# Row maxima of attention scores: high halves only, two key chunks in two row tiles, one maximum over 1024 columns

**Trace summary.** How to read it: one execution, slowest core, us unless ns; L and a number is a source line. 1 busy time by engine, 2 the same in 40 slices (tenths; PEclk the granted TensorE clock), 3 DMA queues, 4 the chain that set the end, 5 groups by cost and what they waited for, 6 DMA issues and landing times.

```text
span 2175.8 us, 25110 instructions
## 1 busy us (share of the span) xinstructions
PE 1842.5 (85%) x7189; PEld 925.7 (43%) x7189; DVE 1421.0 (65%) x2516; ACT 745.3 (34%) x872; POOL 345.8 (16%) x371
## 2 busy tenths in 40 slices
PE   1549999999989999999899999999999999337774
PEld 0224444444544444444444444445444444313332
DVE  4866777776676767766777777666655563327775
ACT  0013333334433333344433333444343334113332
POOL 2600000000006000000050000000510000247776
PEclk9768999999999999999999999999999999568998
DMA  7010000100001001000000000000000000012230
GB/s 238 1 39 0 1 1 0 39 1 1 8 14 37 5 0 39 1 1 1 21 23 6 0 0 0 1 1 20 16 6 0 0 0 1 31 55 61 69 83 21
DMA packets 33164, 45.80 MB, mean 21 GB/s; under 512 B 19836, under 2 KB 21329, under 8 KB 31528
## 3 DMA queue, kind: packets, MB, share of 16 engines
q1 hardware_dynamic: 17796, 25.10, 4.2%
q0 software_dynamic: 10240, 8.80, 1.4%
q10 hardware_dynamic: 5028, 10.66, 1.3%
HBM read 20.91 MB, written 30.74 MB: 24 GB/s over the span
## 4 chain that ended last, share of the span: by engine, by line
PE 60%; DVE 24%; issue 9%; POOL 2%; ACT 2%; SPq 1%; DVEq 1%; DMA 1%; POOLq 0%; ACTq 0%
PE ps_o L658 17%; PE ps_a L574 12%; PE ps_s L754 8%; PE ps_s L755 8%; DVE mx L1184 6%; DVE h L1174 3%; PE ps_a L580 3%; PE ps_o L840 2%; PE ps_m L670 1%; PE ps_m L613 1%; PE ps_s L831 1%; PE ps_m L666 1%; POOL slots_x L495 1%; PE ps_a L820 1%; DVE ln_q L1088 1%
## 5 line engine op out<-in xcount | busy, mean ns | idle before, releaser
L948 ACT ACTIVATE p<-ps_s 128x1024 f32<-128x1024 f32 x512 | 523.7, 1023 | 999.6 <-PE ps_s L755 999.4
L1184 DVE TENSOR_REDUCE mx<-ps_a 128x1 f32<-128x512 f32 x1024 | 685.1, 688 | 241.3 <-PE ps_a L574 232.5
L658 PE MATMUL ps_o<-p,xs 128*64 128x512 f32 x2048 | 555.7, 622 | 0.0
L574 PE MATMUL ps_a<-kh,q 128*128 128x512 f32 x1024 | 439.0, 451 | 68.8 <-DVE mx L1184 49.9
L755 PE MATMUL ps_s<-q,kl 128*128 128x512 f32 x1024 | 405.8, 401 | 3.3
L754 PE MATMUL ps_s<-q,kh 128*128 128x512 f32 x960 | 404.2, 421 | 0.0
L574 PEld LDWEIGHTS ps_a<-kh,q 128*128 128x128 f32 x1024 | 185.0, 191 | 383.2 <-DVE mx L1184 294.3
L754 PEld LDWEIGHTS ps_s<-q,kh 128*128 128x128 f32 x960 | 182.6, 190 | 181.8 <-issue 98.3
L509 POOL COPY xw_now<-xw 128x780 f32 x16 | 13.4, 838 | 1375.1 <-DVE put_at L1288 1313.3
L755 PEld LDWEIGHTS ps_s<-q,kl 128*128 128x128 f32 x1024 | 193.1, 191 | 50.0 <-DVE q L1194 15.9
L658 PEld LDWEIGHTS ps_o<-p,xs 128*64 128x64 f32 x2048 | 102.0, 135 | 175.5 <-issue 165.8
(11 more groups left out here) (180 smaller groups left out, 1469.6 us busy)
## 6 DMA issues: line engine op xcount, KB each, us to landing
slots_x<-h ACTq DMA_DIRECT2D x16, 650.0 KB, 8.3
xhl<-slots_x SPq DMA_DIRECT2D x40, 260.0 KB, 2.7
xh<-in_x SPq DMA_DIRECT2D x8, 528.0 KB, 6.8
xc<-in_x SPq DMA_DIRECT2D x8, 512.0 KB, 8.5
out<-h SPq DMA_DIRECT2D x4, 1024.0 KB, 3.9
out<-p,add_at POOLq DMA_INDIRECT x160, 2.2
slots_x<-xw_now,put_now POOLq DMA_INDIRECT x96, 2.2
xs<-in_L_ffn_w SPq DMA_DIRECT2D x24, 64.0 KB
```

Source lines behind the costliest of these rows:

```text
L574: pe.matmul(ps_a[:, p % 2, :], q1[:, par, qt * P:(qt + 1) * P], kh[:, kc * 512:(kc + 1) * 512], start=True, stop=True).then_inc(a_full, 1)
L658: mm = pe.matmul(ps_o[D * i:D * (i + 1), :], xs[:, 2 * j + i, :], p32[:, j % R32, i * 512:(i + 1) * 512], start=(j == 0), stop=(j == STEPS ...
L948: act.activation(p32[:, j % R32, :], ps_s[:, 2 * (j % 2):2 * (j % 2) + 2, :], ACT.Exp, scale=SCALE).then_inc(p_ready, 1)
L1184: dve.tensor_reduce(mx[:, a % QT, a // QT:a // QT + 1], ps_a[:, p % 2, :], AX.X, ALU.max).then_inc(a_used, 1)
```

**Timings so far.**

| what | value |
|---|---|
| time, median of 3 | 2177.31 us |
| profiled execution, time | 2177.54 us |
| profiled execution, span | 2175.8 us |
| PE busy | 1842.5 us (85%) |
| DVE busy | 1421.0 us (65%) |
| ACT busy | 745.3 us (34%) |
| POOL busy | 345.8 us (16%) |
| mean granted TensorE clock | 0.941 |
| chain that ended last, by engine | PE 60%, DVE 24%, issue 9% |

**Computes.**

```python
def _L0_attn_ref(src, Wq, bq, Wk, bk, Wv, bv, Wo, bo):     # src: (4, 4096, 64)
    q = src @ Wq.T + bq
    k = src @ Wk.T + bk
    v = src @ Wv.T + bv
    row_mask = (q[:, :, 0] != 0) & (k[:, :, 0] != 0)
    mask = row_mask[:, :, None]
    scores = jnp.einsum('bid,bjd->bij', q, k) * (1.0 / math.sqrt(D))
    scores = jnp.where(mask, scores, jnp.float32(-1000000000.0))
    prob = jax.nn.softmax(scores, axis=-1)
    prob = jnp.where(mask, prob, 0.0)
    out = jnp.einsum('bij,bjd->bid', prob, v)
    return out @ Wo.T + bo
```

**Modification.** The weights of the maximum products become `qd`, a copy of the high half of q in both halves of the partitions, written by one more ScalarE activation per group. An entry `A` takes the place of two entries `a`: two products of 64 rows each, one with key chunk 2n on partitions 0 to 63 and one with chunk 2n+1 on partitions 64 to 127, into the two banks of `ps_a`. Both banks have to be free before the first of the two starts. One VectorE operation then reduces both banks, 1024 columns, to two numbers per row. The low half of q no longer enters the maximum; the scores themselves are computed as before. The table RING is written anew with 16 `A` for 32 `a` in each group, and a step with two or more entries makes the first one behind its first two score products and all others at its end.

```diff
-    PLAIN = ["", "", "", "aaa", "aaa", "aa", "a", "aaa", "aaa", "aaa", "aaa", "aaa", "aaa", "aaa", "aa", "", ""]
+    PLAIN = ["", "", "A", "A", "AA", "A", "A", "AA", "A", "A", "AA", "A", "A", "A", "A", "", ""]
     RING = {
         "plain": PLAIN, "last": [""] * 17,
-        "norm": ["", "", "", "", "aaa", "aa", "aaa", "aaaa", "aaaa", "aaaa", "", "aaaa", "aaaa", "", "aaaa", "", ""],
-        "root": ["", "", "", "aaaa", "aaaa", "a", "a", "aaaa", "aaaa", "", "aa", "", "aaaa", "aaaa", "aaaa", "", ""],
-        "taps": ["", "", "tt", "tt", "ttaa", "aaaa", "", "taa", "aaaa", "taa", "aaaa", "taaa", "aaaa", "aaa", "aaaa", "", ""],
-        "keys": ["", "", "k", "a", "aak", "a", "a", "aaa", "k", "aaak", "aaak", "aaaa", "aak", "aaa", "ka", "aaak", "aaaaa"],
-        "logits": ["", "", "", "", "aaal", "aaal", "aaal", "aaal", "aaaal", "aaaal", "aaaal", "aaaal", "aaaa", "", "", "", "c"],
+        "norm": ["", "", "", "", "A", "A", "AA", "AA", "AA", "AA", "", "AA", "AA", "", "AA", "", ""],
+        "root": ["", "", "", "AA", "AA", "A", "A", "AA", "AA", "", "A", "", "AA", "AA", "A", "", ""],
+        "taps": ["", "", "tt", "t", "tA", "tA", "A", "tA", "A", "tA", "tA", "AA", "AA", "tAA", "AA", "A", ""],
+        "keys": ["", "", "k", "", "kA", "A", "A", "A", "k", "k", "AAk", "AAk", "AA", "AAk", "", "k", "AAAA"],
+        "logits": ["", "", "", "A", "Al", "AAl", "Al", "AAl", "Al", "AAl", "AAl", "AAl", "AA", "", "", "", "c"],
     }
...
+        qd = sb("qd", [P, 2, GQ], F32R)
...
-            def a_product(base, p, par, a):
-
-                ring_free(base, p)
-                qt, kc = a % QT, a // QT
-                pe.matmul(ps_a[:, p % 2, :], q1[:, par, qt * P:(qt + 1) * P], kh[:, kc * 512:(kc + 1) * 512],
-                          start=True, stop=True).then_inc(a_full, 1)
+            def a_products(base, p, par, a):
+
+                qt, pair = a % QT, a // QT
+                for half in range(2):
+                    ring_free(base, p + half)
+                for half in range(2):
+                    rows = slice(D * half, D * (half + 1))
+                    kc = 2 * pair + half
+                    pe.matmul(ps_a[:, (p + half) % 2, :], qd[rows, par, qt * P:(qt + 1) * P],
+                              kh[rows, kc * 512:(kc + 1) * 512], start=True, stop=True).then_inc(a_full, 1)
...
-                        if i < len(here):
-                            p, what, n = here[i]
+                        if i == 0 and len(here) >= 2:
+                            p, what, n = here.pop(0)
                             ring(im, g, par, kind, base, p, what, n)
-                    for p, what, n in here[4:]:
+                    for p, what, n in here:
                         ring(im, g, par, kind, base, p, what, n)
...
                 act.activation(q2[0:D, par, :], ps_m[0:D, :], ACT.Identity, bias=bq2[0:D, :])
+                act.activation(qd[:, par, :], ps_m[:], ACT.Identity, bias=bq2[:])
                 act.activation(q1[:, par, :], ps_m[:], ACT.Identity, bias=bq2[:]).then_inc(qh_ready, 1)
...
             def reduce_a(base, p, a):
-                dve.wait_ge(a_full, base + p + 1)
-                dve.tensor_reduce(mx[:, a % QT, a // QT:a // QT + 1], ps_a[:, p % 2, :], AX.X, ALU.max).then_inc(a_used, 1)
+                dve.wait_ge(a_full, base + p + 2)
+                dve.tensor_reduce(mx[:, a % QT, 2 * (a // QT):2 * (a // QT) + 2], ps_a[:], AX.X, ALU.max).then_inc(a_used, 2)
```

More of the change, by code:

```diff
@@ L311, in wait_apart, with places_of @@
             eng.sem_inc(waits[eng.engine], 1)
+        def places_of(entries_so_far):
+            return len(entries_so_far) + entries_so_far.count("A")
         TAP_ENTRIES = PCH * TAPS
@@ L315, in tower @@
         START = TAP_ENTRIES + KEY_ENTRIES
-        START_K = [TAP_ENTRIES + (0 if c == 0 else 1 + (c - 1) * (QT + 1)) for c in range(KC)]
-        START_A = [TAP_ENTRIES + min(2 + c * (QT + 1), KEY_ENTRIES - QT) for c in range(KC)]
-        count = {kind: len("".join(RING[kind])) for kind in RING}
+        START_K = [TAP_ENTRIES + c % 2 + (0 if c < 2 else 2 + (c // 2 - 1) * (2 + 2 * QT)) for c in range(KC)]
+        START_A = [TAP_ENTRIES + min(4 + c * (2 + 2 * QT), KEY_ENTRIES - 2 * QT) for c in range(KC // 2)]
+        count = {kind: places_of("".join(RING[kind])) for kind in RING}
         ROUND = 4 * count["taps"] + count["norm"] + count["root"] + count["keys"] + count["logits"]
@@ L357, in entries @@
                 seen = before_j + RING[kind][j][:i]
-                yield len(seen), what, seen.count(what)
+                yield places_of(seen), what, seen.count(what)
         FILLS = E * CAP // (FR * P)
@@ L635, in start @@
                 pe.wait_ge(q_ready, 1)
-                for c in range(KC + 1):
+                for c in range(KC + 2):
                     if c < KC:
@@ L644, in start @@
                         k_product(0, START_K[c], 0, c)
-                    if c >= 1:
-                        pe.wait_ge(kh_ready, c)
+                    if c >= 3 and c % 2 == 1:
+                        pe.wait_ge(kh_ready, c - 1)
                         for i in range(QT):
-                            a_product(0, START_A[c - 1] + i, 0, (c - 1) * QT + i)
+                            a_products(0, START_A[c // 2 - 1] + 2 * i, 0, (c // 2 - 1) * QT + i)
                 max_rows(0)
@@ L713, in ring @@
                 nxt = im + 1 if kind == "keys" else im
-                if what == "a":
+                if what == "A":
                     if n == 0:
@@ L717, in ring @@
                     if kind == "keys" and n % QT == 0:
-                        pe.wait_ge(kh_ready, KC * nxt + n // QT + 1)
-                    a_product(base, p, 1 - par, n)
+                        pe.wait_ge(kh_ready, KC * nxt + 2 * (n // QT) + 2)
+                    a_products(base, p, 1 - par, n)
                 elif what == "t":
@@ L1313, in start @@
                         new_live(0, 0, 0)
-                    else:
+                    if c >= 3 and c % 2 == 1:
                         for i in range(QT):
-                            reduce_a(0, START_A[c - 1] + i, (c - 1) * QT + i)
+                            reduce_a(0, START_A[c // 2 - 1] + 2 * i, (c // 2 - 1) * QT + i)
                 dve.wait_ge(zero_out, 16 * FILLS)
```

**After the run.** New time over old: 1.1493, so slower.

The changed kernel takes 2501.02 us (median of 4 runs, 2495.27 to 2503.85), the kernel before beside it 2176.69 us: a ratio of 1.1493, with a 95% interval of 1.1469 to 1.1517. It is slower by 324 us, 15%, where 45 us had been forecast as the likeliest case and 2310 us was the upper end of the range.

A forecast was written before the change was run, and what follows sets the result against it. TensorE's program order was taken to bound the attention stretch, VectorE close behind. Row tiles -100, switches +75, VectorE -30, hand-over +135 gave about +80 us at worst; +45 was taken: 2222 us, 8 in 10 between 2110 and 2310.

The forecast's parts named there:

- The direction: Whole kernel: forecast slower, chance 0.59, against 0.36 for faster and 0.05 for the same.
- the price of the hand-over of both banks: Attention steps: the next entry waits for the whole reduction of both banks, costing 135 us in all.
- 0.7 us for each of some 150 steps with two entries: Attention steps with two entries: 3.5 us and more where four products had 2.84, 105 us in all.
- 0.5 us for each of some 60 with a tap product and an entry: Attention steps of tap and entry: waiting for the reduction adds some 30 us in all.
- From entry to entry: Between entries in the attention stretch: 0.53 us to VectorE's start, then a 1.2 us reduction, at least 1.75 us.
- the old step with four maximum products: Attention step of the kernel before, from 422.13 to 424.97: taken to hold four maximum products and last 2.84 us.
- Part of it hides in waits that exist already: TensorE's order: part of the +80 us worst case falls into existing waits, so +45 us was taken.
- The saving of the row tiles: TensorE's maximum products: two row tiles side by side save about 0.2 us per pair, 100 us in all.
- 75 us for switches: TensorE's queue: one or two more shape switches per pair, at 0.1 us each, take back 50 to 100 us.
- The 30 us that the forecast took off for VectorE's cheaper operation: VectorE's reductions: one of 1024 columns takes 1.2 us against 1.29 for two, 46 us mostly off the path; 30 counted.

**Why the prediction missed.**

The direction was right, slower, and the size was not: 2222 us with a range up to 2310 us, against 2501 us. The step that failed is the price of the hand-over of both banks, 135 us in the sum and 236 us by the runs, together with two terms that the sum did not have: 112 us for the new table and the places of its entries, and the lower clock.

- **The main cause: the two banks change hands together.** One VectorE operation reads both, so TensorE can't fill one while the other is read. In the changed kernel's trace an entry (the pair of products that fills both banks) and the next lie 1.99 us apart (404.52 to 406.51), with both engines idle in turn for 0.83 and 0.89 us. Put into the kernel before as its only change, this wait took it from 2176 to 2405 us. Taken out of the changed kernel it gave back 136 us; with products of 128 rows instead of the row tiles, 236 us.

- **The prediction named this cause and priced it too low.** It took 0.7 us for each of some 150 steps with two entries and 0.5 us for each of some 60 with a tap product and an entry, 135 us in all. The first price is near what was measured, but by luck. From entry to entry it reckoned with 1.75 us where it was 1.99 to 2.11: 0.63 us to VectorE's start instead of 0.53, 1.23 us for the reduction, and 0.13 us to the next product (406.38 to 406.51 us), which it left out. So a step with two entries became 4.10 us, not 3.5. And it took 2.84 us (422.13 to 424.97 us of the kernel before) for the old step with four maximum products, which is a step with three; one with four took 3.42 (418.71 to 422.13 us). The two errors cancel, 4.10 less 3.42 being 0.68.

- **What made 236 us of the 135.** Take the two kernels that have products of 128 rows in place of the row tiles, one in which each bank is given back alone and one in which both change hands together. From the first to the second a step with a tap and an entry went from about 3.42 to 4.26 us, 0.8 and not 0.5. The step with three entries between two weighings, one in each group with taps, went from 5.5 to 7.6 us. The start of the program, whose first group of maxima goes through the same two banks, became longer too: the attention groups begin at 189.9 us instead of 167.8, 22 us that no term counted. Another 45 us of the 236 lie in steps that ran at the lower clock.

- **"Part of it hides in waits that exist already" is not borne out.** The forecast took off 35 us for this. In the attention stretch of the kernel before TensorE was idle for only 95 us of 1640, so there was little slack to take up a wait, and in the changed kernel it was idle for 306 us of 1953.

- **The table and the bunching were not in the sum.** With the banks given back one by one and products of 128 rows, the new table and its places still took 2290 us, 114 above before. Spreading the same entries over each step gave 55 of them back (2235 us). The remaining 57 us belong to the steps that the table chooses; they show in the groups with taps, keys and the router, and which step loses them stays open.

- **The clock was left out.** The granted clock of the attention stretch fell from 0.99 to 0.92. Its two levels are 2.4 and 1.2 GHz, so by an estimate from the 0.92 about 16% of 1953 us ran at the lower one, where a weighing takes 1.98 us instead of 1.08. Two groups with the same program took 65.1 us at a clock of 0.97 and 69.5 us at 0.88. When three more score products were made in TensorE's waits, the kernel got 35 us faster, from 2501 to 2466 us, and a group with a layer norm went from 58.1 us at 0.88 to 53.9 us at 0.97; some groups gained nothing. The Trainium skill, in "TensorE: Matmul & The Clock Gate", Part 1, says that the throttled state is the default and that activity releases it; that agrees with the 0.88 that became 0.97 when TensorE got more to do. The whole share of the clock in the 324 us was not isolated; 35 us is what this one filling gave back, net of its own work, and it left the stretch at 0.94.

- **The saving of the row tiles was judged rightly to be small, but it has no fixed sign.** The forecast had 100 us saved less 75 us for switches. With both banks handed over together the row tiles, with the copy of q that they need, saved the same 25 us (2526 to 2501 us); with a bank each they cost 75 us (2290 to 2365 us). The two tiles do run side by side: a pair starts at 404.52 and the next score product at 404.95, 0.43 us, and the pair ends after 0.51 us where two products of 128 rows behind a weighing end after 0.72. The earlier end helps the hand-over: with it a step with two entries took 4.10 us instead of some 4.35. In TensorE's order itself there is next to nothing to save: a step with one pair took 2.57 us, one with two products of 128 rows 2.60. With a bank each, a step with two pairs took 3.97 us where four products of 128 rows took 3.78, and the clock of the attention stretch was 0.94 instead of 0.97; how the 75 us divide between the two was not isolated. The Trainium skill, "TensorEngine Tiling (Array Packing)", says under "Tiling Modes" that a change of mode drains the engine. This trace fits that, with 0.49 us for the first score product behind a pair where the one behind it takes 0.40, but it does not show the drain itself. The 30 us that the forecast took off for VectorE's cheaper operation were not isolated either; the reductions were busy for 58 us less.

The 324 us can be written as steps from one kernel to the next: the new choice of steps 57 us, bunches 55 us, both banks in one operation 236 us, row tiles -25 us. That they add up shows nothing, as each is the difference of two neighbouring kernels. Their sizes depend on the order: with the row tiles put in first, these cost 75 us and the hand-over 136 us.

**What to carry to other kernels.**

Two banks are worth having only as long as they are given back apart: one reading operation over both saves an operation start (VectorE's reductions were busy for 627 us here instead of 685) and makes the two engines take turns. Before merging operations, compare the producer's distance between fills in the timeline with the length of the merged read plus both latencies; if the fills lie closer, the merge puts the difference into the producer's queue. When a step length is taken from a timeline as the base of such a sum, count the instructions in it first. Count idle time that a change brings to TensorE twice, once as the wait and once as the lower clock of the work behind it, and spread small producers over the step instead of bunching them.

**What the runs showed of the hardware that had not been expected.**

- TensorE's waits of 0.3 to 3 us went with a lower granted clock of whole groups, but not evenly. In the changed kernel it was 0.88 to 0.91 in those with the layer norm, with waits of 0.34 to 2.13 us, and 0.71 to 0.80 in those with the router, with waits of 1.42 and one of 2.89 us (in the one at 0.71), where before it was 0.97 to 1.00. It stayed at 0.97 in most groups with taps, where waits of 0.75 to 0.83 us return in nearly every step. Work of no use put into the waits raised it in the groups with the layer norm (to 0.97) and, over the whole kernel, paid for itself.
- Row tiles can save time or cost it in the same kernel: -25 us where both banks are handed over together, +75 us where each bank is given back alone.
- A reduction of 1024 columns over two banks takes 1.23 us, where two of 512 columns back to back take 1.29 us: merging saves 0.06 us, and no more.
